# Splitting the first weight load and the last store of an eight-core transformer block, with new instruction orders

## The chip, the cores and the metric

One Trainium2 chip, 8 cores. Each core runs the same program on its own two of the sixteen sequences; nothing is exchanged between cores. The metric is the device time of the slowest core, in microseconds (us), as a median over runs. The engines of a core are named PE (TensorE matmuls, PEld its weight loads), DVE (VectorE), ACT (ScalarE), POOL (GpSimd) and SP (SyncE, which here only issues DMAs). Each has its own queue of instructions, works through it strictly in order, and waits on semaphores.

## The reference

For x of shape 16 x 256 x 256 (sequences, positions, channels), all float32:

```python
x = x + attention(layernorm(x))    # 16 query heads, 4 key/value heads, D=128, causal
x = x + ffn(layernorm(x))          # down( silu(x Wg) * (x Wu) ), hidden 1024
x = x + rwkv_block(layernorm(x))   # time mix (k, v, r projections) and channel mix
x = x + ffn(layernorm(x))          # the same ffn weights again
```

In the attention q and k get a layer norm over D with gain and bias, then a rotary embedding.

## The kernel before

**Products.** A float32 product is made of three PE passes: each operand is held as a rounded part ("hi", made by an ACT copy) and a remainder ("lo", made by a subtraction on DVE or POOL), and `products` (L202) issues hi*hi, hi*lo and lo*hi at L206. So a weight can be used only after its DMA, its ACT copy (`wg_round`, L791) and its subtraction (`wg_rest`, L444 to 448).

**Attention.** Work is cut into eight tasks t, a pair (head group g, sequence s) each: (0,0) (0,1) (1,0) (1,1) (2,0) (3,0) (2,1) (3,1). The weights of a head group are 768 columns (QC = 512 for four query heads, 256 for k and v), in two halves k = 0, 1 of the contraction, each loaded by one DMA of 384 KB (`load_wg`, L516 to 520). A task has three units u: q of row block 0, q of row block 1, and k with v of both. Per unit: `project` on PE (two banks in turn, so that `project` of a unit waits until `normalise` has read the unit two before it), `moment` on DVE (means and variances), `power` and `shift` on POOL, `normalise` on ACT (L832, result qn), then `first`, `second` and `rotate` (the rotary products with tables tabA, tabB and their sum, L412, L426, L441; each on DVE or POOL as the order says), `turnq` (transposes into a bank, L615), `qhi` and `qlo`. `scores`, `maxima`, `exps`, `rinv`, `even`, `turnp`, `phi`, `plo`, `sums`, `ohi`, `olo`, `out` and `add` follow. The tables are made once on DVE (`tables`, L387 to 395) from the DMAs rope and low.

**FFN.** For each of four (layer, sequence) passes n: `fstat`, `froot`, `fxhat`, `fturn`, `fxhi`, `fxlo`, then for eight hidden chunks `up` (24 matmuls), `silu` (ACT), `gate` (DVE), `hhi` (ACT), `hlo` (DVE or POOL) and `down` (12 matmuls for the two row blocks, accumulated over the chunks in the two halves of one bank, ACC). `fadd` (L1126) adds the 128 x 512 bank to x; for n = 2 and 3 SP then stores the sequence with one DMA of 256 KB (L549).

**RWKV.** Per sequence s: `rstat` to `ryhat`, `rturn.s.0`, `rshift`, `diff`, `mix` (DVE, L1155), `mixhi` (ACT, L904), `mixlo` (DVE or POOL, L475), `proj.s.0/1/2`, `floor`, `wexp`, `rtanh`, `gr`, `ge`, `o`, `ohat`, `orest` (L481), `rout`, `yadd` (L1194), `yroot`, `yhat`, `rturn.s.1`, then `key`, `val`, `cr`, `gain`.

**Order.** Nothing is scheduled at run time: four long lists, TENSOR_ORDER, SCALAR_ORDER, GPSIMD_ORDER and VECTOR_ORDER, name the stages of each engine in order, and which list a subtraction or a rotary step stands in decides whether DVE or POOL does it. `warm.n` stands for n bf16 matmuls of 128 x 512 on zeros whose result is not used (L778). SP's order is written out in the code:

```python
load_x(0)
sp.dma_start(ident...); load_wg(0)
sp.dma_start(rope...)
load_x(1); load_wg(1)
sp.dma_start(low...); load_wo(0); load_wg(2); load_wo(1)
# cols, six pieces of the FFN weights, load_wg(3), load_wo(2), load_wo(3)
sp.wait_ge(turned["turnq"], U * NT)   # then seven pieces of RWKV weights
```

Of the kernel before, what the change touches and what calls it, by code (L numbers as in the profile page):

```python
# [90 lines left out]
def stages_of(text):  # L91
# [5 lines left out]
    warm.11 warm.11 turnx.0 warm.2 warm.9 project.0.0 project.0.1 turnx.1 project.0.2 warm.7 project.1.0  # L97
    turnq.0.0 warm.2 project.1.1 warm.5 turnq.0.1 turnq.0.2 project.1.2 scores.0.0 project.2.0 scores.0.1
    turnq.1.0 scores.0.2 project.2.1 turnq.1.1 turnq.1.2 project.2.2 turnp.0.0 scores.1.0 project.3.0 scores.1.1
    sums.0.0 turnp.0.1 turnp.0.2 project.3.1 turnq.2.0 scores.1.2 turnq.2.1 sums.0.1 project.3.2 turnq.2.2  # L100
    project.4.0 scores.2.0 scores.2.1 turnp.1.0 turnp.1.1 turnp.1.2 out.0 scores.2.2 project.4.1 turnq.3.0
    turnq.3.1 turnq.3.2 project.4.2 sums.1.0 sums.1.1 scores.3.0 scores.3.1 turnp.2.0 turnp.2.1 turnp.2.2
    project.5.0 project.5.1 turnq.4.0 scores.3.2 out.1 turnq.4.1 project.5.2 turnq.4.2 sums.2.0 sums.2.1
    scores.4.0 project.6.0 scores.4.1 turnp.3.0 turnp.3.1 turnp.3.2 project.6.1 sums.3.0 out.2 scores.4.2
    turnq.5.0 turnq.5.1 project.6.2 turnq.5.2 project.7.0 sums.3.1 scores.5.0 turnp.4.0 scores.5.1 turnp.4.1
    turnp.4.2 out.3 scores.5.2 turnq.6.0 sums.4.0 sums.4.1 project.7.1 project.7.2 turnq.6.1 turnq.6.2 out.4
    turnp.5.0 turnp.5.1 turnp.5.2 scores.6.0 scores.6.1 sums.5.0 sums.5.1 scores.6.2 turnq.7.0 turnq.7.1
    turnq.7.2 out.5 turnp.6.0 turnp.6.1 scores.7.0 turnp.6.2 scores.7.1 sums.6.0 fturn.0 sums.6.1 up.0.0
    scores.7.2 up.0.1 up.0.2 turnp.7.0 out.6 up.0.3 down.0.0 turnp.7.1 turnp.7.2 sums.7.0 down.0.1 up.0.4
    sums.7.1 up.0.5 out.7 down.0.2 down.0.3 up.0.6 down.0.4 fturn.1 up.0.7 down.0.5 up.1.0 up.1.1 down.0.6  # L110
    down.0.7 up.1.2 up.1.3 down.1.0 down.1.1 rturn.0.0 up.1.4 down.1.2 up.1.5 down.1.3 up.1.6 up.1.7 down.1.4
    down.1.5 proj.0.0 down.1.6 down.1.7 proj.0.1 proj.0.2 rturn.1.0 warm.4.1 rout.0 warm.8.1 proj.1.0 rturn.0.1
    proj.1.1 proj.1.2 key.0.0 key.0.1 key.0.2 rout.1 key.0.3 cr.0 val.0.0 rturn.1.1 val.0.1 val.0.2 val.0.3
    key.1.0 key.1.1 key.1.2 key.1.3 fturn.2 cr.1 up.2.0 up.2.1 up.2.2 val.1.0 val.1.1 up.2.3 up.2.4 val.1.2
    down.2.0 val.1.3 down.2.1 down.2.2 up.2.5 up.2.6 down.2.3 up.2.7 fturn.3 down.2.4 down.2.5 up.3.0 up.3.1
    down.2.6 up.3.2 down.2.7 up.3.3 down.3.0 down.3.1 up.3.4 down.3.2 up.3.5 up.3.6 down.3.3 up.3.7 down.3.4
# [1175 lines left out]
```

## Time and profile before

| | us |
|---|---|
| median of 3 runs | 277.04 (277.04 to 277.18) |
| the profiled execution, its own time | 277.31 |
| its span, first to last instruction, slowest core (core 7) | 275.2 |
| spans of the eight cores | 274.6 to 275.2 |
| PE busy | 259.6 (94%) |
| DVE busy | 206.9 (75%) |
| ACT busy | 192.6 (70%) |
| POOL busy | 126.2 (46%) |

The time of an execution holds some 2.1 us around the span. A row of the timeline gives start, duration, engine, line, operation, output<-inputs, sizes and a count, and in brackets the idle time of the engine before it and what ended that. In a table by stretches each engine has its busy time and number of instructions.

### The profile page before, as it was taken

The page shows a single profiled execution, that of the slowest core. Times are in us where ns is not written, and L with a number is a line of the kernel's source. Part 1 is how long each engine was busy: PE and PEld are TensorE (multiplying, and loading weights), DVE is VectorE, ACT ScalarE, POOL GpSimd, SP SyncE. Part 2 cuts the span into 40 slices and gives each one's busy share as a digit, 9 for nine tenths or more (in the row PEclk, how much of TensorE's full clock was granted, in tenths as well). Part 3 has the DMA queues.
Part 4 walks back from the last instruction along what each step waited for, and adds up shares of the span by engine and source line. Part 5 has one row for each costly group of instructions (what it writes and reads, how often), then busy time and mean ns, then how long its engine had stood idle before and what let it go on. Part 6 is the DMA issues. An engine that isn't in the chain of part 4 may idle for free.

```text
span 275.2 us, 5645 instructions; the slowest of 8 cores (274.6 to 275.2 us)
## 1 busy us (share of the span) xinstructions
PE 259.6 (94%) x1915; PEld 234.6 (85%) x1915; DVE 206.9 (75%) x643; ACT 192.6 (70%) x503; POOL 126.2 (46%) x140
## 2 busy tenths in 40 slices
...
GB/s 154 300 306 319 66 100 4 1 0 2 1 0 80 0 2 1 68 12 0 129 266 107 0 2 0 1 2 0 4 0 0 2 1 2 0 2 0 40 2 38
DMA packets 5292, 13.87 MB, mean 50 GB/s; under 512 B 656, under 2 KB 1936, under 8 KB 5264
## 3 DMA queue, kind: packets, MB, share of 16 engines
...
q8 instruction: 15, 0.25, 0.4%
...
## 4 chain that ended last, share of the span: by engine, by line
PE 71%; ACT 12%; DVE 10%; issue 3%; POOL 2%; ACTq 0%; POOLq 0%
PE bank L206 59%; PE bank L778 4%; PE bank L642 4%; PE bank L615 3%; ACT probs L854 3%; ACT probs L865 3%; ACT qn L832 2%; DVE q_stats L1007 1%; PE bank L573 1%; POOL m L412 1%; ACT qT_hi L808 1%; PE bank L628 1%; DVE mixf L1155 1%; DVE wg_lo L447 1%; DVE q_mv L1012 1%
## 5 line engine op out<-in xcount | busy, mean ns | idle before, releaser
L206 PE MATMUL bank<-xT_hi,fw_hi 128*128 128x256 f32 x128 | 36.5, 286 | 0.3 <-DVE xT_lo L1116 0.3
L206 PE MATMUL bank<-xT_lo,fw_hi 128*128 128x256 f32 x128 | 36.0, 281 | 0.0
L206 PE MATMUL bank<-xT_hi,fw_lo 128*128 128x256 f32 x128 | 36.0, 281 | 0.0
L832 ACT ACTIVATE qn<-bank,minus,rstd 128x128 f32<-128x128 f32 x80 | 31.1, 481 | 4.7 <-POOL minus L961 4.6
L966 POOL TENSOR_TENSOR rstd<-qve,half 128x4 f32<-128x4 f32 (+1 forms) x24 | 24.3, 1011 | 16.5 <-DVE below L1016 16.2
L1122 DVE TENSOR_TENSOR f_h<-f_h,bank 128x256 f32<-128x256 f32 x32 | 13.4, 418 | 22.8 <-ACT f_h L879 22.7
L491 POOL TENSOR_TENSOR f_h_lo<-f_h,f_h_hi 128x256 fp32r<-128x256 f32 x7 | 6.0, 862 | 51.8 <-ACT f_h_hi L884 51.8
L865 ACT ACTIVATE probs<-bank,negmax 128x128 f32<-128x128 f32 (+1 forms) x64 | 26.9, 446 | 1.8 <-DVE negmax L1081 1.7
L206 PE MATMUL bank<-wg_hi,xT_hi 128*128 128x512 f32 (+1 forms) x64 | 23.7, 371 | 1.7 <-ACT qn L832 1.7
L206 PEld LDWEIGHTS bank<-xT_hi,fw_hi 128*128 128x128 f32 x128 | 24.1, 188 | 1.1 <-DVE xT_lo L1116 1.1
L884 ACT CAST f_h_hi<-f_h 128x256 fp32r<-128x256 f32 x32 | 13.0, 407 | 16.1 <-PE bank L206 13.3
L854 ACT ACTIVATE probs<-probs,rinv 128x128 f32<-128x128 f32 (+1 forms) x64 | 24.3, 493 | 0.0
L206 PEld LDWEIGHTS bank<-xT_lo,fw_hi 128*128 128x128 f32 x128 | 24.1, 188 | 0.0
L206 PEld LDWEIGHTS bank<-xT_hi,fw_lo 128*128 128x128 f32 x128 | 24.1, 188 | 0.0
L879 ACT ACTIVATE f_h<-bank 128x256 f32<-128x256 f32 x32 | 12.3, 385 | 16.6 <-PE bank L206 14.3
L206 PE MATMUL bank<-wg_hi,xT_lo 128*128 128x512 f32 (+1 forms) x64 | 22.2, 347 | 0.0
L206 PE MATMUL bank<-wg_lo,xT_hi 128*128 128x512 f32 (+1 forms) x64 | 22.1, 345 | 0.0
L206 PE MATMUL bank<-qT_hi 128*128 128x128 f32 (+1 forms) x64 | 20.2, 316 | 0.0
L426 POOL TENSOR_TENSOR m<-qn,tabB 128x512 f32<-128x512 f32 (+1 forms) x14 | 16.9, 1210 | 5.8 <-ACT qn L832 5.8
L778 PE MATMUL bank<-idle 128*128 128x512 bf16 x59 | 17.9, 461 | 1.3 <-POOL top L982 1.3
L1007 DVE BATCH_NORM_STATS2 q_stats<-bank 128x6 f32<-128x128 f32 x80 | 18.1, 285 | 1.0 <-PE bank L206 1.0
L412 POOL TENSOR_TENSOR m<-qn,tabA 128x512 f32<-128x512 f32 x13 | 17.7, 1374 | 2.4 <-DVE tabC L395 2.4
...
## 6 DMA issues: line engine op xcount, KB each, us to landing
...
```

What stands on the lines that cost most here:

```text
L206: mm = pe.matmul(out, lhs[a], rhs[b], start=first and n == 0, stop=last and n == 2, skip_group_check=True)
L412: eng.tensor_tensor(m1[:, u, 0:n * D].rearrange("p (h d) -> p h d", d=D), qn[:, u, 0:n * D].rearrange("p (h d) -> p h d", d=D), a, ALU.mul ...
L426: eng.tensor_tensor(o[:, :, ::-1, :], q, b, ALU.mult).then_inc(split("second", t, u)[0], 1)
L778: pe.matmul(G[0][:, :] if tail else W[:, :], idle[:, 0:P], idle[:, :], start=True, stop=True, skip_group_check=True)
L832: a = act.activation(qn[:, u, h * D:(h + 1) * D], bank[:, at:at + D], ACT.Identity, scale=rstd[:, u, h:h + 1], bias=minus[:, u, h:h + 1])
L854: a = act.activation(pr, pr, ACT.Copy, scale=rinv[:, b * REP + h:b * REP + h + 1])
L865: a = act.activation(probs[:, u, h * keys:(h + 1) * keys], bank[:, h * keys:(h + 1) * keys], ACT.Exp, bias=negmax[:, r:r + 1], accum_out=r ...
L879: act.activation(f_h[:, t % 2, :], G[t % 2][:, 0:SEQ], ACT.Silu).then_inc(silu, 1)
L884: act.copy(f_hs[0][:, d % 2, :], f_h[:, d % 2, :]).then_inc(h_hi, 1)
L966: pool.tensor_tensor(rstd[:, u, 0:n], qve[:, u, 0:n], half[:, 0:n], ALU.pow).then_inc(rstd_ready, 1)
L1007: a = dve.bn_stats(q_stats[:, u, h, :], bank[:, at:at + D])
L1122: dve.tensor_tensor(h, h, G[t % 2][:, SEQ:2 * SEQ], ALU.mult).then_inc(h_made, 1)
```

## The change

1. **First head group in four pieces.** The load of group 0 is four DMAs: for k = 0, 1 the 512 q columns (256 KB each) into `wg_loaded`, then for k = 0, 1 the 256 k/v columns (128 KB each), which share one semaphore. `wghi.0.k` and `wglo.0.k` handle 512 columns; new stages `kvhi.k` (ACT) and `kvlo.k` (POOL) handle the other 256. `project.0.2` alone waits for `kvlo`.
2. **Last FFN pass by row blocks.** For n = 3 the two row blocks accumulate in two banks, `last_down` counts each block's last product, `fadd.3` is two additions of 128 x 256, and SP stores each block by a DMA of 128 KB. The other sequence is stored as before.
3. **Orders.** All four lists are new. Warm matmuls at the start: 11, 5, 2, 7, 9 and later 2, where there were 11, 11, 2, 9, 7, 2, 5.

```diff
 def load_wg(g):
     for k in range(NK):
-        sp.dma_start(wg_raw[:, g % WG_BUFS, k, :], w_group[k, g]).then_inc(wg_loaded[g % WG_BUFS][k], 16)
+        if g == 0:
+            sp.dma_start(wg_raw[:, 0, k, 0:QC], w_group[k, 0, :, 0:QC]).then_inc(wg_loaded[0][k], 16)
+        else:
+            sp.dma_start(wg_raw[:, g % WG_BUFS, k, :], w_group[k, g]).then_inc(wg_loaded[g % WG_BUFS][k], 16)
+    if g == 0:
+        for k in range(NK):
+            sp.dma_start(wg_raw[:, 0, k, QC:GW], w_group[k, 0, :, QC:GW]).then_inc(kv_loaded, 16)
...
+    if g == 0 and u == 2:
+        for k in range(NK):
+            pe.wait_ge(*split("kvlo", k))
...
+def kv_round(k, _):
+    act.wait_ge(kv_loaded, NK * 16)
+    act.copy(wg[0][:, 0, k, QC:GW], wg_raw[:, 0, k, QC:GW]).then_inc(kv_hi, 1)
...
+    if n == LAST_FFN and d == 0:
+        pe.wait_ge(*release(BANK_USES[-len(R)]))
     for b in range(NB):
-        mm = products(pe, ACC[:, b * HID:(b + 1) * HID], ..., down_of(d), d == 0 and b == 0, d == NF - 1)
-    mm.then_inc(down, 1)
+        o = LAST_ACC[b] if n == LAST_FFN else ACC[:, b * HID:(b + 1) * HID]
+        mm = products(pe, o, ..., down_of(d), d == 0 and (b == 0 or n == LAST_FFN), d == NF - 1)
+        if n == LAST_FFN and d == NF - 1:
+            mm.then_inc(last_down, 1)
+    if n < LAST_FFN or d < NF - 1:
+        mm.then_inc(down, 1)
...
+    if n == LAST_FFN:
+        for b in range(NB):
+            dve.wait_ge(last_down, b + 1)
+            dve.tensor_tensor(rows(n % 2, b), LAST_ACC[b], rows(n % 2, b), ALU.add).then_inc(f_added, 1)
+        return
...
-for s in range(NSEQ):
-    sp.wait_ge(f_added, NSEQ + s + 1)
-    sp.dma_start(out[s]..., x[:, s * NB:(s + 1) * NB, :]).then_inc(stored, 16)
+sp.wait_ge(f_added, NSEQ + 1)
+sp.dma_start(out[0]..., x[:, 0:NB, :]).then_inc(stored, 16)
+for b in range(NB):
+    sp.wait_ge(f_added, NSEQ + b + 2)
+    sp.dma_start(out[1, b * P:(b + 1) * P, :], x[:, NB + b, :]).then_inc(stored, 16)
```

Starts of the new lists (PE, ACT, POOL, DVE), as far as the prediction speaks of them:

```
PE   warm.11 warm.5 turnx.0 warm.2 warm.7 project.0.0 project.0.1 project.0.2 turnx.1 warm.9 project.1.0
     turnq.0.0 turnq.0.1 project.1.1 turnq.0.2 project.1.2 scores.0.0 scores.0.1 project.2.0
ACT  wghi.0.0 wghi.0.1 xhi.0 kvhi.0 kvhi.1 normalise.0.0 wghi.1.0 wghi.1.1 wohi.0 xhi.1 normalise.0.1 vhi.0
     wohi.1 wghi.2.0 normalise.0.2 qhi.0.0 fwhi.0 fwhi.1 qhi.0.1 normalise.1.0 qhi.0.2 fwhi.2 fwhi.3 wghi.2.1
     normalise.1.1 exps.0.0
POOL lnroot.0 kvlo.1 kvlo.0 power.0.0 shift.0.0 lnroot.1 power.0.1 shift.0.1 first.0.0 power.0.2 shift.0.2
     rotate.0.1 power.1.0 shift.1.0 rotate.0.2 wglo.1.1 power.1.1 shift.1.1
DVE  lnstat.0 lnx.0 wglo.0.0 wglo.0.1 xlo.0 moment.0.0 lnstat.1 moment.0.1 scaled lnx.1 tables.1 tables.0
     moment.0.2 xlo.1 second.0.0 vlo.0 rotate.0.0 second.0.1 first.0.1 moment.1.0
```

where the lists before began

```
PE   warm.11 warm.11 turnx.0 warm.2 warm.9 project.0.0 project.0.1 turnx.1 project.0.2 warm.7 project.1.0
     turnq.0.0 warm.2 project.1.1 warm.5 turnq.0.1 turnq.0.2 project.1.2 scores.0.0 project.2.0 scores.0.1
ACT  wghi.0.0 wghi.0.1 xhi.0 wghi.1.0 wghi.1.1 normalise.0.0 xhi.1 normalise.0.1 wohi.0 wohi.1 fwhi.0 vhi.0
     wghi.2.0 normalise.0.2 qhi.0.0 wghi.2.1 fwhi.1 normalise.1.0
POOL lnroot.0 lnroot.1 power.0.0 shift.0.0 power.0.1 shift.0.1 first.0.0 first.0.1 power.0.2 shift.0.2
DVE  lnstat.0 lnx.0 wglo.0.0 wglo.0.1 xlo.0 lnstat.1 moment.0.0 wglo.1.0 scaled lnx.1 moment.0.1 tables.1
     tables.0 second.0.0 moment.0.2 xlo.1
```

In the RWKV stage PE goes from `rturn.1.0 warm.4 rout.0 warm.8 proj.1.0 rturn.0.1 proj.1.1 proj.1.2 key.0.0` to `rturn.1.0 warm.8 rout.0 proj.1.0 proj.1.1 rturn.0.1 warm.4 proj.1.2 key.0.0`, and DVE from `diff.1.0 orest.0 mix.1.0 mix.1.1 yadd.0 mix.1.2 yhat.0 floor.1 diff.0.1 mix.0.3` to `diff.1.0 mix.1.0 orest.0 mixlo.1.0 mix.1.1 yadd.0 mix.1.2 yhat.0 floor.1 mixlo.1.2 diff.0.1 mix.0.3` (`mixlo.1.0` and `mixlo.1.2` were on POOL). At the end of the attention `fwhi.4` and `wohi.3` move on ACT to just before `exps.6.0`, and `wolo.3` goes from DVE to POOL, ahead of `rotate.7.2`.

## Rows read from the trace of the kernel before

**Rows 1.** Stretches of the slowest core: us, busy PE PEld DVE ACT POOL, clock, DMA

```profile
12.00:20.00 8.00, 4.81 (x22) 3.68 (x21) 7.33 (x38) 4.18 (x9) 3.90 (x5) 0.81 0.99 301
20.00:30.00 10.00, 9.75 (x43) 5.88 (x42) 8.46 (x38) 8.53 (x15) 7.69 (x8) 0.81 0.83 275
...
22.00:23.00 1.00, 1.00 (x4) 0.43 (x3) 0.96 (x6) 0.87 (x1) 1.00 (x1) 0.50 1.10 270
...
30.00:40.00 10.00, 9.42 (x71) 8.36 (x69) 9.59 (x36) 9.27 (x28) 9.32 (x9) 1.00 0.25 80
40.00:60.00 20.00, 18.82 (x131) 16.39 (x129) 19.08 (x73) 20.00 (x62) 17.25 (x21) 1.00 0.01 2
60.00:90.00 30.00, 29.72 (x223) 27.42 (x221) 26.85 (x95) 27.18 (x86) 25.28 (x26) 1.00 0.06 19
...
180.00:210.00 30.00, 26.40 (x209) 24.15 (x208) 26.83 (x77) 19.23 (x44) 11.52 (x15) 1.00 0.01 1
```

**Rows 2.** Timeline of PE, 0 to 32 us

```profile
1.31 7.59 PE L778 MATMUL bank<-idle 128*128 128x512 bf16 x22 [1.31 <-POOL top L982]
...
11.36 0.58 PE L206 MATMUL bank<-wg_hi,xT_hi 128*128 128x512 f32 x1
...
18.41 0.58 PE L206 MATMUL bank<-wg_hi,xT_hi 128*128 128x256 f32 x1 [1.50 <-ACT qn L832]
...
21.15 3.00 PE L778 MATMUL bank<-idle 128*128 128x512 bf16 x7
...
27.26 0.50 PE L206 MATMUL bank<-wg_hi,xT_hi 128*128 128x512 f32 x1 [0.25 <-ACT qn L832]
```

**Rows 3.** Timeline of ACT, 0 to 45 us

```profile
8.73 0.83 ACT L791 CAST wg_hi<-wg_raw 128x768 fp32r<-128x768 f32 x1 [0.22 <-DMA wg_raw<-w_group]
...
14.12 0.83 ACT L791 CAST wg_hi<-wg_raw 128x768 fp32r<-128x768 f32 x1 [0.88 <-DMA wg_raw<-w_group]
16.85 1.51 ACT L832 ACTIVATE qn<-bank,minus,rstd 128x128 f32<-128x128 f32 x4 [1.90 <-POOL minus L961]
...
26.40 0.81 ACT L832 ACTIVATE qn<-bank,minus,rstd 128x128 f32<-128x128 f32 x2 [1.10 <-POOL minus L961]
```

**Rows 4.** Timeline of DVE, 0 to 32 us

```profile
10.47 0.69 DVE L1053 TENSOR_TENSOR xT_lo<-bank,xT_hi 128x512 fp32r<-128x512 f32 x1
...
14.63 0.95 DVE L447 TENSOR_TENSOR wg_lo<-wg_raw,wg_hi 128x768 fp32r<-128x768 f32 x1
```

**Rows 5.** Timeline of POOL, two stretches

```profile
21.79 3.02 POOL L412 TENSOR_TENSOR m<-qn,tabA 128x512 f32<-128x512 f32 x2 [2.40 <-DVE tabC L395]
...
55.36 1.84 POOL L447 TENSOR_TENSOR wg_lo<-wg_raw,wg_hi 128x768 fp32r<-128x768 f32 x1
```

**Rows 6.** RWKV stage, timeline of DVE

```profile
198.12 2.14 DVE L1155 SCALAR_TENSOR_TENSOR mixf<-yh,cols,hT 128x256 f32<-128x256 f32 x4
200.19 0.68 DVE L1194 SCALAR_TENSOR_TENSOR y<-bank,y 128x512 f32<-128x512 f32 x1
```

**Rows 7.** RWKV stage, timeline of PE

```profile
203.80 0.67 PE L573 MATMUL bank<-ident,yh 128*128 128x128 f32 x4 [1.03 <-DVE yh L1038]
207.66 0.35 PE L206 MATMUL bank<-mix_hi,rw_hi 128*128 128x256 f32 x1 [0.36 <-DVE mix_lo L475]
```

**Rows 8.** The end of the program, timeline of all engines

```profile
268.37 0.42 DVE L1122 TENSOR_TENSOR f_h<-f_h,bank 128x256 f32<-128x256 f32 x1 [0.93 <-ACT f_h L879]
...
271.36 0.69 DVE L1126 TENSOR_TENSOR x<-bank,x 128x512 f32<-128x512 f32 x1 [1.07 <-PE bank L206]
272.08 0.40 SPq L549 DMA_DIRECT2D out<-x  x1
```

**Rows 9.** The end in quarters of a microsecond; the last column is GB/s

```profile
273.25:273.50 0.25, 0.00 (x0) 0.00 (x0) 0.00 (x0) 0.00 (x0) 0.00 (x0) 1.00 1.01 344
```

**Rows 10.** Span and mean granted clock of single cores

```profile
core 0: 274.8 us, clock 1.000
...
core 2: 275.0 us, clock 0.985
```

More of the change, by code:

```diff
@@ L49 @@
 NT = len(ORDER)
-SHARED = ("wglo", "wolo", "fwlo", "rwlo", "mixlo", "orest", "klo", "hlo", "diff", "xyadd", "tables", "first",
+SHARED = ("kvlo", "wglo", "wolo", "fwlo", "rwlo", "mixlo", "orest", "klo", "hlo", "diff", "xyadd", "tables", "first",
           "second", "biased", "rotate")
@@ L96 @@
 TENSOR_ORDER = stages_of("""
[L97 to L116, printed above, removed]
@@ L143 @@
+    silu.3.5 hhi.3.4 hhi.3.5 silu.3.6 silu.3.7 hhi.3.6 hhi.3.7
 """)
 GPSIMD_ORDER = stages_of("""
[L145 to L148 removed]
@@ L154 @@
-    rotate.7.1 second.7.2 rotate.7.2 fwlo.2 fwlo.4 froot.0 hlo.0.0 fwlo.3 hlo.0.1 rwlo.0 hlo.0.3 froot.1
-    rroot.0.0 rroot.0.1 hlo.1.2 hlo.1.6 mixlo.0.1 mixlo.0.2 rroot.1.0 mixlo.1.0 mixlo.1.1 yroot.0 rroot.1.1
-    mixlo.1.2 orest.1 yroot.1 diff.1.1 froot.2 hlo.2.2 froot.3 hlo.3.2
+    lnroot.0 kvlo.1 kvlo.0 power.0.0 shift.0.0 lnroot.1 power.0.1 shift.0.1 first.0.0 power.0.2 shift.0.2
+    rotate.0.1 power.1.0 shift.1.0 rotate.0.2 wglo.1.1 power.1.1 shift.1.1 rotate.1.0 power.1.2 shift.1.2
```

163 lines of the change are left out of this document (95 added, 68 removed).

## The prediction

> **What bounds the kernel now.** I read the busy time by stretches first. From 60 us on PE is all but full (29.72 of 30 us), so there only PE's own work counts. Before that it is not. In 12 to 30 us DMA is full (share 0.99 and 0.83), PE idle or on warm matmuls, and from 40 to 60 us ACT is busy 20.00 of 20 us, while PE has gaps. One later stretch, 180 to 210 us, has PE at 26.4 of 30 [rows 1]. Then I read the start engine by engine. The second half of the first weights lands at 8.7 us, its copy and subtraction take 0.83 and about 1 us, and `project.0.0` starts at 11.36 [rows 2 to 4]. `project.0.2` waits for `normalise.0.0` until 18.41, `project.1.1` for `normalise.0.2` until 27.26 [rows 2]. Behind the second stands a chain DVE tables, two POOL products of 3.02 us, `power.0.2`, ACT [rows 5]. The chain of waits says the same: DVE and POOL hold the path to 38 us, ACT to 62, PE almost alone afterwards, broken at 192 to 207 us by the layer norms of the RWKV stage [rows 6, 7]. The end is last product, one addition of 0.69 us, one issue, one store [rows 8].
>
> PE's real work is the same after the change. What can change is how late PE gets into its full stretch, the RWKV break, and the end.
>
> **Part 1, the first weights.** Ahead of the last q piece there are 256 KB less to load (2 x 384 KB become 2 x 256 KB; x and ident stay). At the 301 GB/s of the full stretch [rows 1] that is 0.85 us. The copy shrinks from 768 to 512 columns: 0.83 to 0.55 us, in proportion. The subtraction, 0.95 us for 768 [rows 4], becomes 0.67, as the 0.69 of the 512-wide `xlo` right behind it confirms: 0.28 less. Sum 0.85 + 0.28 + 0.28 = 1.4 us. PE must be free too: with 16 instead of 22 warm matmuls ahead of the first transposes and 9 behind them at 0.22 us each, it is at about 10.0 us. So `project.0.0` starts at 10.0, 1.35 us earlier. Bounds: 0.5 us if the landing does not move at all (only the two widths count), 1.6 if it moves with more than the rate.
>
> The pieces of k and v cost two copies of 0.28 us on ACT and two subtractions on POOL, each a third of the 1.84 us of 768 columns [rows 5], 1.2 us in all. ACT has idled there (1.90 us before `normalise.0.0`) [rows 3] and POOL waits for the first moments, so both are covered; without that cover `power.0.0` would be 1.2 us later. The new wait of `project.0.2` on them ends long before its wait for `normalise.0.0`. SP issues two DMAs more, 0.4 us each, as the one issue of [rows 8]; rope, x1 and the rest are issued 0.8 us later, but the DMA engines are full then, and they land in the same order behind the same bytes: nothing.
>
> **Part 2, the start in its new order.** Take t0 as the end of `moment.0.0` on DVE: 14.7 us before (its next instruction starts at 14.63 [rows 4]), 13.35 after. DVE then does `lnstat.1` (1.2 us, done before t0 in the old order) instead of `wglo.1.0` (0.87), and the tables end at t0+7.35 where they ended at t0+6.95. But only one POOL product of 1.5 us, not two of 3.02 [rows 5], stands before `power.0.2`. So that comes 1.1 us earlier against t0, 2.4 us in all.
>
> ACT decides what is left of this. It now does `wghi.1.0` and `wghi.1.1`, 2 x 0.83 us, after `normalise.0.0`; before they filled idle time (0.88 us still idle at 14.12) [rows 3]. From `normalise.0.0` to 40 us ACT had idled 0.6 us to 20 us, 1.5 in 20 to 30 and 0.7 in 30 to 40 [rows 1], 2.8 us. From then to 62 us it is full, so PE's gaps there end as early as ACT does. The sum for ACT: start 1.35 earlier, 1.67 more work behind it, 2.8 us of old idle gone, new idle back. I walk the new list for that: it waits 0.65 us for `turnx.1`, which is now behind `project.0.2`, and 0 to 1.3 us for `turnq.0.0`, plus a few tenths. I take 1.3 us. Gain 1.35 - 1.67 + 2.8 - 1.3 = **1.2 us**, with bounds 0.2 (new idle 2.4) and 2.0 (new idle 0.5).
>
> The clock enters here. In the core of these rows it was granted at half, 1.2 GHz, for some 7 us: 0.81 on average in each of two stretches of 8 and 10 us, 0.50 at 22 us [rows 1]. It fell while PE sat mostly idle ahead of `project.0.2` (the last 1.50 us of it in the row), and `project.0.2` and 7 warm matmuls (3.00 us) ran in it [rows 2]. Now PE idles from 13 to 17 us in one piece, so the fall is as likely, and 9 warm matmuls stand ahead of `project.1.0`. At 0.43 us each they cost 3.9 instead of 2.0 us. That is the upper half of the 0 to 1.3 us above. Yet core 0, at full clock throughout, had a span of 274.8 us, core 2, with the longest loss, 275.0 [rows 10], so the clock was not on the path before.
>
> **Part 3, attention.** Between 62 and 130 us PE is full and the work equal: 0. At its end `fwhi.4` and `wohi.3` (1.06 us each) now stand right ahead of `exps.6.0`; wohi.3 was already in that stretch, and ACT had 0.5 us idle before it. `wolo.3` takes 2.4 instead of 1.2 us on POOL, ahead of `out.5` and `rotate.7.2`; by its queue it ends at about 133 us, where `out.5` began. PE waits there about 1.1 us in all, on ACT and DVE, before and after. I take 0.1 us lost, bounds -0.3 and +0.6. SP's wait on the last `turnq` moves by some 2.9 us of `out.5`; the RWKV weights are not read for 10 us more: nothing.
>
> **Part 4, RWKV break.** The chain from `fadd.1` goes over `mix`, `yadd.0` (200.19), `yhat.0`, `rturn.0.1` (203.80) and `mix.0.3` to `key.0.0` (207.66) [rows 6, 7]. DVE now does `mixlo.1.0` (0.7 us) before `yadd.0`, and `orest.0`, for which `rout.0` waits, only after `mix.1.0` (0.9 us). Before, four `mix` halves of 2.14 us stood ahead of `yadd.0`, running beside POOL's subtractions. Walking it, `rout.0` ends at 200.3 instead of 199.5 and `yadd.0` starts 0.3 us later; `mixlo.1.2`, 0.7 us ahead of `diff.0.1`, adds some 0.15. The warm matmuls fit in the gap. I take **0.45 us lost**, bounds 0.2 gained and 1.0 lost (both subtractions on the path in full).
>
> **Part 5, the end.** The wait for the second bank is on a tanh 30 us earlier: free. The first block's product ends 0.35 us before the last; its addition of 128 x 256 takes some 0.42 us (a gate of that shape [rows 8]) and is done when the second block is. So the last addition ends 0.27 us earlier than the one of 0.69. SP is still issuing the first block's store (0.40 us), which holds the second back to a start about 0.2 us earlier than 272.08. The last 128 KB of the 256 KB stream at 344 GB/s [rows 9] behind the first: with the first block's data already moved, 0.38 us less. Sum **0.55 us**, bounds 0.2 (two DMAs hinder each other's completion) and 0.8. The Trainium skill (DMA: Bandwidth & Descriptors, Bandwidth) says to batch DMAs to 1 MiB or more for 75% of the peak, which speaks against both splits. By the page's fitted 2.0 us plus bytes over 436 GB/s for one DMA, halving a store saves 0.3 us of data, and the part would be 0.5 us.
>
> **Sum.** 1.2 - 0.1 - 0.45 + 0.55 = 1.2; with 0.15 us for further gaps of PE in 40 to 62 us that close with the earlier POOL work, 1.35 us. The profiled execution took 277.31 us, 0.27 above the median of the runs. 277.31 - 1.35 = 275.96; against the median, 277.04 - 1.35 = 275.7 us.
>
> **The rivals.**
> *ACT eats the start.* Its 1.67 us of moved copies and a low clock in the nine warm matmuls bring the new idle to 2.4 us or more. For it: ACT is full from 40 us on [rows 1]. Against: the 2.8 us of old idle. Then 277.04 - 0.1 + 0.1 + 0.45 - 0.55 = 276.9. Chance 0.20.
> *Everything fits.* New idle on ACT 0.5 us, the RWKV chain as before. For it: two POOL products on the path become one. Then 2.0 + 0.55 = 2.55 less, 274.5. Chance 0.20.
> *The landing stays.* If the first landings are set by how slowly the first DMAs start and not by bytes, the first weights gain only 0.55 us for the widths. Then 277.04 - (1.35 - 0.85) = 276.5. Chance 0.06. This is the rival in which the change does not do what it says.
> *POOL holds the start: slower.* POOL takes `wglo.1.1` and `wglo.2.0`, 1.84 us each [rows 5], ahead of `power.1.1` and `power.2.1`; it was busy 9.32 of 10 us from 30 to 40 [rows 1]. By my walk `wglo.1.1` ends 0.4 us before `power.1.1` is due. If it starts over 0.4 us late, each further delay goes straight into `normalise.1.1` and `project.2.0`; at 1.84 us it turns the gain of 1.2 at the start into 0.6 lost, and 277.04 + 0.6 + 0.1 + 0.45 - 0.55 = 277.6. The Trainium skill (SBUF — State Buffer, two separate sides) says that a DVE operation with two SBUF inputs and a POOL operation exclude each other for a whole instruction, which would make such a delay likelier. Chance 0.08.
> Forecast 0.46.
>
> **How the numbers follow.** 275.7 is the likeliest case; its own range is 275.0 to 276.4. The range 274.3 to 277.0 takes in "everything fits" with its margin and "ACT eats the start", and leaves out the slower case and the outer tails. 0.2%, 0.55 us, is about what a measurement of this kernel can tell from no change, so faster is below 276.5: the forecast, "everything fits", and half of the landing case with a small part of the ACT case, 0.46 + 0.20 + 0.03 + 0.06 = 0.75. Same 0.17. Slower 0.08.
>
> **What the profile would show.** `project.0.0` at about 10.0 us; `project.0.2` at 17; `project.1.1` at 25 to 28 and `scores.0.0` near 31.9 (33.3 before); ACT's idle from `normalise.0.0` to 40 us about 1.3 us; PE's first full stretch 1.2 us earlier; `key.0.0` 0.45 us further behind `fadd.1` than the 16.2 us before; from the last product to the end of the span 3.4 instead of 3.9 us. It is wrong if `project.0.0` starts after 10.8, if ACT idles over 2.4 us, if `power.1.1` starts late behind `wglo.1.1`, or if RWKV's break grows by over 1 us.

## The result, and the profile after

The changed kernel takes 273.98 us (median of 4 runs, 273.79 to 274.16) against 277.11 (277.04 to 277.29, 4 runs) of the kernel before on the same chip. The ratio is 0.9886, 95% interval 0.9869 to 0.9903: 3.1 us faster. The forecast was 275.7, the range 274.3 to 277.0. The direction was right, the size was not: less than half of it was foreseen, and the result lies just outside the range. The profiled execution took 274.09 us, with spans of 270.7 to 272.3 us.

The stretches of core 7, in the columns of [rows 1]:

```profile
12.00:20.00 8.00, 4.74 (x22) 4.15 (x21) 7.58 (x42) 3.90 (x7) 3.95 (x5) 0.81 0.99 286
20.00:30.00 10.00, 8.02 (x45) 5.36 (x43) 9.81 (x37) 9.18 (x19) 6.53 (x8) 0.99 0.95 306
30.00:40.00 10.00, 9.68 (x67) 8.33 (x67) 9.77 (x40) 10.00 (x27) 7.62 (x10) 1.00 0.23 82
40.00:60.00 20.00, 19.17 (x131) 16.40 (x131) 18.21 (x79) 20.00 (x65) 18.56 (x20) 1.00 0.01 2
```

DVE is busy 9.81 of 10 us from 20 to 30 (8.46 before), and ACT reaches its full stretch at 30 instead of 40 us. The timeline of PE, 9 to 32 us, answers to [rows 2]:

```profile
10.46 0.50 PE L205 MATMUL bank<-wg_hi,xT_hi 128*128 128x512 f32 x1 [0.52 <-DVE xT_lo L1083]
16.75 0.48 PE L205 MATMUL bank<-wg_hi,xT_hi 128*128 128x256 f32 x1 [3.26 <-ACT qn L862]
20.23 2.15 PE L803 MATMUL bank<-idle 128*128 128x512 bf16 x9
22.59 0.47 PE L205 MATMUL bank<-wg_hi,xT_hi 128*128 128x512 f32 x1 [0.21 <-ACT qn L862]
26.63 0.66 PE L634 MATMUL bank<-ident,m 128*128 128x128 f32 x4 [1.13 <-POOL m L444]
27.04 0.48 PE L205 MATMUL bank<-wg_hi,xT_hi 128*128 128x512 f32 x1
```

The nine warm matmuls took 2.15 us, not the 3.9 feared. The clock did fall behind the 3.26 us of idle PE: the products of `project.0.2` start 0.21 us apart, those of the same size in `project.1.2` 0.12. It was back before the warm matmuls. The timeline of ACT, the same stretch, answers to [rows 3], the timeline of POOL to [rows 5]:

```profile
8.46 0.62 ACT L817 CAST wg_hi<-wg_raw 128x512 fp32r<-128x512 f32 x1 [1.45 <-DMA wg_raw<-w_group]
15.19 1.50 ACT L862 ACTIVATE qn<-bank,minus,rstd 128x128 f32<-128x128 f32 x4 [5.02 <-POOL minus L991]
16.58 1.57 ACT L817 CAST wg_hi<-wg_raw 128x768 fp32r<-128x768 f32 x2
20.47 0.59 ACT L838 CAST xT_hi<-bank 128x512 fp32r<-128x512 f32 x1 [1.37 <-PE bank L589]
28.41 1.50 ACT L862 ACTIVATE qn<-bank,minus,rstd 128x128 f32<-128x128 f32 x4 [0.35 <-POOL minus L991]
```

```profile
13.80 1.01 POOL L996 TENSOR_TENSOR rstd<-qve,half 128x4 f32<-128x4 f32 x1 [2.12 <-DVE below L1046]
21.09 1.27 POOL L415 TENSOR_TENSOR m<-qn,tabA 128x512 f32<-128x512 f32 x1 [2.48 <-DVE tabC L398]
28.95 1.82 POOL L450 TENSOR_TENSOR wg_lo<-wg_raw,wg_hi 128x768 fp32r<-128x768 f32 x1
31.00 1.02 POOL L996 TENSOR_TENSOR rstd<-qve,half 128x4 f32<-128x4 f32 x1 [0.23 <-DVE below L1046]
```

The first POOL row is `power.0.0`. It lasts 1.01 us. Before, on the same core, it lasted 1.68:

```profile
14.79 1.68 POOL L966 TENSOR_TENSOR rstd<-qve,half 128x4 f32<-128x4 f32 x1 [1.27 <-DVE below L1016]
```

In the changed kernel `wglo.1.1` ends at 30.77, ahead of `power.1.1` at 31.00. The RWKV stage on PE answers to [rows 7]:

```profile
202.47 0.67 PE L589 MATMUL bank<-ident,yh 128*128 128x128 f32 x4 [0.72 <-DVE yh L1068]
206.32 0.36 PE L205 MATMUL bank<-mix_hi,rw_hi 128*128 128x256 f32 x1 [0.76 <-DVE mix_lo L483]
```

The end, timeline of DVE and of SP, and its quarters, answers to [rows 8, 9]:

```profile
269.23 0.78 DVE L1158 TENSOR_TENSOR x<-bank,x 128x256 f32<-128x256 f32 x2 [0.71 <-PE bank L205]
269.68 0.82 SPq L565 DMA_DIRECT2D out<-x  x2
```

```profile
270.50:270.75 0.25, 0.00 (x0) 0.00 (x0) 0.00 (x0) 0.00 (x0) 0.00 (x0) 1.00 0.82 287
...
271.25:271.50 0.25, 0.00 (x0) 0.00 (x0) 0.00 (x0) 0.00 (x0) 0.00 (x0) 1.00 0.62 209
```

**Where the 3.2 us of span come from.** Each entry is the mean over the eight cores of the profiled execution, in us. Core 7 alone shows less at the start, because its first x landed late in this execution: its first statistics on DVE begin at 4.38 us, before at 3.39.

| stretch | before | after | difference |
|---|---|---|---|
| start to `project.0.0` | 11.34 | 9.77 | -1.57 |
| `project.0.0` to `scores.0.0` | 21.78 | 21.05 | -0.73 |
| `scores.0.0` to the end of `add.7` | 132.09 | 132.37 | +0.28 |
| `add.7` to `fadd.1` | 26.69 | 26.73 | +0.04 |
| `fadd.1` to `key.0.0` | 15.47 | 15.67 | +0.20 |
| `key.0.0` to the end of the last product | 63.72 | 63.20 | -0.52 |
| last product to the end of the last addition | 0.73 | 0.46 | -0.27 |
| last addition to the end of the span | 3.06 | 2.38 | -0.68 |
| sum | 274.88 | 271.63 | -3.25 |

### The profile page after: what moved, and what is told of

It is laid out like the page before. It is cut to its first block, busy times and chain, and to the rows that moved or that the text cites. A ratio compares the mean times of both kernels' runs of the same rounds, so it can differ in the third digit from the quotient of the medians.

```text
span 272.3 us, 5631 instructions; the slowest of 8 cores (270.7 to 272.3 us)
## 1 busy us (share of the span) xinstructions
PE 256.6 (94%) x1904; PEld 233.2 (86%) x1904; DVE 203.7 (75%) x637; ACT 190.0 (70%) x503; POOL 134.8 (49%) x149
## 4 chain that ended last, share of the span: by engine, by line
PE 67%; DVE 12%; ACT 6%; POOL 6%; issue 5%; DMA 2%; SPq 0%; POOLq 0%; DVEq 0%; ACTq 0%
PE bank L205 59%; PE bank L661 3%; PE bank L634 3%; DMA wg_raw<-w_group 2%; DVE q_stats L1037 2%; ACT probs L884 1%; POOL rstd L996 1%; PE bank L589 1%; POOL m L444 1%; ACT qn L862 1%; DVE m L429 1%; PE bank L647 1%; ACT probs L895 1%; DVE q_mv L1042 1%; POOL m L415 1%
## 5 line engine op out<-in xcount | busy, mean ns | idle before, releaser
L996 POOL TENSOR_TENSOR rstd<-qve,half 128x4 f32<-128x4 f32 (+1 forms) x24 | 25.6, 1065 | 14.3 <-DVE below L1046 14.3
L499 POOL TENSOR_TENSOR f_h_lo<-f_h,f_h_hi 128x256 fp32r<-128x256 f32 x10 | 8.0, 802 | 46.1 <-ACT f_h_hi L914 46.1
L205 PEld LDWEIGHTS bank<-wg_hi,xT_hi 128*128 128x128 f32 x64 | 12.5, 196 | 8.3 <-ACT qn L862 6.2
L1083 DVE TENSOR_TENSOR pT_lo<-bank,pT_hi 128x512 fp32r<-128x512 f32 x24 | 16.0, 684 | 4.3 <-ACT pT_hi L838 4.3
L444 POOL TENSOR_TENSOR m<-m 128x512 f32<-128x512 f32 (+1 forms) x15 | 16.5, 1101 | 4.9 <-DVE m L429 2.6
```

Of the source, the lines that this page charges most:

```text
L205: mm = pe.matmul(out, lhs[a], rhs[b], start=first and n == 0, stop=last and n == 2, skip_group_check=True)
L444: eng.tensor_tensor(m1[:, u, 0:n], m1[:, u, 0:n], m2[:, u, 0:n], ALU.add).then_inc(split("rotate", t, u)[0], 1)
L996: pool.tensor_tensor(rstd[:, u, 0:n], qve[:, u, 0:n], half[:, 0:n], ALU.pow).then_inc(rstd_ready, 1)
L1083: dve.tensor_tensor(lo, turn_bank(use)[:, 0:width], hi.bitcast(F32), ALU.subtract).then_inc(turned_lo[use[0]], 1)
```

## Experiments

Sixteen kernels ran, in jobs of two or four. In each job the kernel before ran beside them: 277.48, 277.42, 277.56, 277.49 and 278.10 us in order. "Start landmarks" are means over the eight cores, of a profiled execution each.

### The three parts alone

*e1_tail_only*: the kernel before with the two additions and two stores of the end. *e2_orders_only*: the four new lists, old load, old end. *e3_load_only*: the four pieces of the first weights in the old lists (`kvhi` behind `xhi.0`, `kvlo` behind `lnroot.0`; 5 and 7 warm matmuls at the start, as in the new list). *e4_no_tail*: the changed kernel with the old end.

```diff
-LAST_FFN = 2 * NSEQ - 1
+LAST_FFN = 99                      # e2, e3, e4: old end
...
-sp.dma_start(wg_raw[:, 0, k, 0:QC], ...); then the two k/v pieces
+sp.dma_start(wg_raw[:, g % WG_BUFS, k, :], w_group[k, g])   # e1, e2: old load
```

> The kernel before with the last FFN pass, addition and store by row blocks alone, orders and loads as before. Theory A (the end is worth what the two profiles show: the second block's addition ends 0.3 us earlier behind the last product, and from there to the end of the span 2.3 instead of 3.1 us): 1.0 to 1.1 us faster than before, 276.0 to 276.1. Rival B (the prediction's size: 0.55 us; the rest of the profile's difference is the spread of a store's completion): 276.5 to 276.6.

> The kernel after with the first weights in two pieces of 384 KB again and the end in one bank, one addition and one store: only the four orders are new. Theory A (the orders give the start its shorter chain behind the tables, about 1 us, and spare the two waits of the last two FFN passes on xT_lo, 0.5 us; RWKV loses 0.2 us): 275.8, and PE's stretch from key.0.0 to the last product 63.2 us where it was 63.7. Rival B (the orders only pay together with the early first weights, since ACT is full from 40 us on): 276.5 to 277.1.

> The kernel before with the first weights in four pieces alone, with their copies on ACT behind xhi.0 and their subtractions on POOL behind lnroot.0, and 16 and 9 warm matmuls where there were 22 and 11, so that PE is free in time; all else in the old order. Theory A (1.3 to 1.5 us earlier at project.0.0, and the old chain over DVE carries it through to PE's full stretch): 275.7 to 276.0. Rival B (the wait for x1, rope and low, or ACT's full stretch, takes it back): 276.7 to 277.1, with project.0.0 early and the first addition to x of the attention not.

> The kernel after with the last FFN pass in one bank, one addition and one store of 256 KB again. Theory A (the end is worth 1.0 to 1.1 us here too): 275.0 to 275.1, and DVE's last addition to the end of the span 3.1 us again. Rival B (0.55 us): 274.5.

Measured against the kernel before: e1 276.97 us, ratio 0.9982 (0.9971 to 0.9992). e2 277.45, 0.9993 (0.9983 to 1.0003). e3 277.05, 0.9980 (0.9969 to 0.9991). e4 274.68, 0.9903 (0.9890 to 0.9915).

The end alone gives 0.5 us in time, rival B's size. Orders alone give nothing, the load split alone gives 0.5 (rival B in both), and both together give 2.8 us; e4's 274.68 is nearer to rival B than to theory A. The kernel before, e2, e3 and e4 have the same end and differ in orders and load alone. **So the two only pay together.** The landmarks say why; `lnstat.1` is the DVE stage that waits for the second sequence's x:

| kernel | `project.0.0` | `lnstat.1` begins | `normalise.0.0` | `xlo.1` ends | `scores.0.0` | `add.7` ends | time |
|---|---|---|---|---|---|---|---|
| before | 11.34 | 11.40 | 16.75 | 23.88 | 33.12 | 165.21 | 277.11 |
| e2 orders | 11.44 | 14.88 | 16.42 | 23.71 | 32.74 | 165.40 | 277.45 |
| e3 load | 9.88 | 11.69 | 16.54 | 23.68 | 33.09 | 164.91 | 277.05 |
| after | 9.77 | 12.97 | 14.51 | 21.80 | 30.82 | 163.19 | 273.98 |

In e3 the first product comes 1.46 us earlier, close to what the forecast had for it (1.35), and 0.2 us of it is left at `normalise.0.0`. DVE, timeline of core 7 in e3:

```profile
9.48 0.68 DVE L1082 TENSOR_TENSOR xT_lo<-bank,xT_hi 128x512 fp32r<-128x512 f32 x1
12.32 0.42 DVE L1056 BATCH_NORM_STATS2 ln_stats<-x 128x6 f32<-128x256 f32 x1 [2.16 <-issue]
```

DVE idles 2.16 us in `lnstat.1` until x1 lands (at 12.29 us on this core), with `moment.0.0` queued behind it. From there DVE is full, 12.0 us to the end of `xlo.1` (12.5 before). The new list puts `moment.0.0` first and needs 10.33 us from there to the end of `xlo.1`, in e2 and in the changed kernel alike: it starts with the first product's statistics (13.38 in e2, 11.47 after) and not with x1. Before, DVE started early and had a longer list; in e2 it starts 2 us later and has a shorter one, and the two cancel. Only with an early first product does the short list pay.

### One entry of the new lists put back

*e5_lnstat_back* and *e6_product_back*, both from the changed kernel:

```diff
-DVE  xlo.0 moment.0.0 lnstat.1 moment.0.1
+DVE  xlo.0 lnstat.1 moment.0.0 moment.0.1        # e5
-POOL first.0.0 power.0.2        DVE second.0.1 first.0.1 moment.1.0
+POOL first.0.0 first.0.1 power.0.2   DVE second.0.1 moment.1.0   # e6
```

> The changed kernel with one pair of stages swapped back on DVE: lnstat.1, which waits for the second sequence's x, stands ahead of moment.0.0 again. Theory A: x1's landing (about 12.3 us in the kernel with the load split alone, where DVE sat idle 2.16 us for it) was what held the old start; the swap back makes moment.0.0 end 1.2 us later (about 14.9 instead of 13.6 on core 7), project.0.2 comes 1.2 us later after project.0.0 (7.5 instead of 6.3 us), and the time is 274.9 to 275.3. Rival B: the start has slack behind this point (ACT idles 1.4 us more at turnx.1), so the time stays within 0.3 us of 274.0.

> The changed kernel with first.0.1 moved back to POOL, ahead of power.0.2, as in the old lists (one product of 128x512 more, 1.5 us). Theory A: the second part of the gain is that only one POOL product stands between the tables and power.0.2; then normalise.0.2 comes about 1 us later (25.3 instead of 24.3 on core 7), and the time is 274.5 to 275.0. Rival B: ACT and DVE have enough other work there, the time stays within 0.3 us of 274.0.

e5: 275.47 us, ratio 0.9922 (0.9907 to 0.9938). `normalise.0.0` comes at 15.68 instead of 14.51 and `scores.0.0` at 31.85 instead of 30.82. On cores 0 to 3, whose mean granted clock was 0.987 to 0.994, the last addition ends 0.67 us later (269.90 against 269.23); cores 4 to 7 had 0.969 to 0.974 in that profile and are left out of this one figure. Theory A on its place; the cost is some 0.7 us by the trace and 1.0 by the ratios, less than the 1.2 expected.

e6: 274.63 us, ratio 0.9897 (0.9884 to 0.9910), `scores.0.0` 0.73 us later, `add.7` 0.71. That is theory A in the trace. In time the ratio says 0.3 us and its interval overlaps that of the changed kernel, so the cost is shown by the landmarks and not by the time. ACT now waits for POOL ahead of `normalise.0.2`, timeline of core 2:

```profile
25.43 0.81 ACT L862 ACTIVATE qn<-bank,minus,rstd 128x128 f32<-128x128 f32 x2 [1.33 <-POOL minus L991]
```

### The same entries opened in the old lists

All with the load split and the old end. *e7*: `moment.0.0` ahead of `lnstat.1` on DVE. *e8*: also `first.0.1` from POOL to DVE. *e9*: also `lnroot.1` on POOL behind `shift.0.0`. *e15*: the old lists as in e3, with x1 issued right behind the two q pieces. *e16*: as e15, with `wglo.1.0` behind `xlo.1` on DVE.

```diff
-DVE  xlo.0 lnstat.1 moment.0.0 wglo.1.0           SP  load_wg(0) [q, kv], rope, load_x(1)
+DVE  xlo.0 moment.0.0 lnstat.1 wglo.1.0  # e7-e9  SP  load_wg(0) [q], load_x(1), [kv], rope  # e15, e16
-POOL lnroot.0 kvlo.1 kvlo.0 lnroot.1 power.0.0 shift.0.0
+POOL lnroot.0 kvlo.1 kvlo.0 power.0.0 shift.0.0 lnroot.1   # e9
```

> The old orders with the load split (277.05 in the run before), and on DVE moment.0.0 ahead of lnstat.1. Theory A: project.0.2 comes 1.3 us earlier after project.0.0 (6.9 instead of 8.2 us), but the tables still follow x1's landing and two POOL products follow the tables, so project.1.1 and the end stay: 276.6 to 277.1. Rival B: this one wait was the whole lock, the time falls by 1.2 us to about 275.8.

> The same as e7_old_moment_first, and first.0.1 moved from POOL to DVE, as the new lists have it. Theory A: with both locks open the old orders pass on most of the earlier first product: 275.8 to 276.3. Rival B: the other entries of the old lists (ACT's first copies of the second group's weights ahead of normalise.0.0, the PE order) hold it as well, and it stays within 0.3 us of 277.0.

> The kernel with the old orders, the load split, moment.0.0 first on DVE and first.0.1 on DVE (277.4 and project.0.2 8.8 us behind project.0.0 in the run before), and on POOL lnroot.1 behind shift.0.0 instead of ahead of power.0.0. In that run POOL sat in lnroot.1, waiting for lnstat.1 on DVE, before it could start power.0.0, so the swap on DVE had opened nothing. Theory A: three entries together were the lock (DVE's lnstat.1, POOL's lnroot.1, the product on POOL); project.0.2 now comes about 7.2 us behind project.0.0 (then ACT's two copies of the second group's weights, which end near 15.4 us, hold it), and the time is 275.8 to 276.4. Rival B: the old ACT and PE orders hold the rest; project.0.2 comes earlier, but the time stays within 0.3 us of 277.2.

> The old orders with the load split, and the second sequence's x (256 KB) issued right behind the two q pieces instead of behind the k and v pieces and rope. Theory A: DVE's chain in the old lists starts when x1 lands; lnstat.1 now starts at about 10.3 instead of 11.7 us, and though wglo.1.0 then waits for ACT's copy of the second group's weights (0.5 to 1 us), xlo.1 ends 0.5 to 1 us earlier (22.8 to 23.2 against 23.7), and the time falls to 276.2 to 276.7. Rival B: the landings of the later weights, in front of ACT, are the lock: xlo.1 moves but scores.0.0 stays at 33.1 and the time at 277.0 to 277.4.

> As e15_x1_early, and wglo.1.0 on DVE behind xlo.1, so that DVE does not wait for the second group's weights. Theory A: moment.0.0 starts at 11.5 as in the changed kernel, xlo.1 ends at about 21.8 to 22.0, scores.0.0 begins 1 to 2 us earlier than 33.1, the time is 275.4 to 276.4. Rival B: xlo.1 ends at 22 but scores.0.0 stays at 33.1, 277.0 to 277.4.

| kernel | `normalise.0.0` | `project.0.2` | `xlo.1` ends | `scores.0.0` | time | ratio |
|---|---|---|---|---|---|---|
| e3 | 16.54 | 18.10 | 23.68 | 33.09 | 277.05 | 0.9980 (0.9969 to 0.9991) |
| e7 | 17.00 | 18.56 | 24.01 | 33.26 | 277.00 | 0.9979 (0.9969 to 0.9989) |
| e8 | 16.85 | 18.41 | 23.82 | 33.14 | 277.38 | 0.9988 (0.9962 to 1.0014) |
| e9 | 15.23 | 17.01 | 24.09 | 33.26 | 277.90 | 1.0016 (1.0006 to 1.0025) |
| e15 | 15.09 | 16.65 | 22.92 | 33.06 | 277.79 | 0.9996 (0.9971 to 1.0020) |
| e16 | 14.85 | 16.40 | 22.74 | 32.83 | 277.30 | 0.9987 (0.9960 to 1.0015) |

In time, my theory A missed in e8, e9, e15 and e16, and rival B's "no change" held, if read by the ratios (the kernel before was at 278.10 us in the job of e15 and e16, and e9 is even 0.16% slower). In e7 theory A got the end right and the place wrong. In e7 and e8 the swap on DVE opened nothing, because POOL still had `lnroot.1` ahead of `power.0.0` and waited for DVE there. In e9 `normalise.0.0` is 1.3 us earlier, but PE has `turnx.1`, which needs x1's norm, ahead of `project.0.2` (core 2):

```profile
16.94 1.11 PE L588 MATMUL bank<-ident,f_xhat 128*128 128x128 f32 x4 [3.53 <-DVE f_xhat L1067]
```

In e16 `project.0.2` is 1.7 us earlier than in e3 and the end of `xlo.1` 0.9, and then `normalise.0.2` is held by POOL's two products, while ACT had itself waited for the first FFN weights ahead of it (core 3, POOL and ACT):

```profile
20.33 3.01 POOL L416 TENSOR_TENSOR m<-qn,tabA 128x512 f32<-128x512 f32 x2 [2.40 <-DVE tabC L399]
22.36 1.06 ACT L826 CAST fw_hi<-fw_raw 128x1024 fp32r<-128x1024 f32 x1 [0.95 <-DMA fw_raw<-w_ffn]
25.27 0.81 ACT L859 ACTIVATE qn<-bank,minus,rstd 128x128 f32<-128x128 f32 x2 [0.85 <-POOL minus L988]
```

So the old lists hold the start at several places. Opening one, two or three of them moved landmarks by 1 to 2 us up to the next hold, left `scores.0.0` within 0.3 us of its place, and gave nothing in the time.

### The new start in front of the old lists

*e13_new_start*: load split and new lists up to about 30 us, then the old lists, old end.

```diff
 PE  ... project.1.2 scores.0.0 scores.0.1 project.2.0 scores.0.2    # new up to here
-turnq.1.0 turnq.1.1 project.2.1 turnp.0.0 turnq.1.2 ...
+turnq.1.0 project.2.1 turnq.1.1 turnq.1.2 project.2.2 turnp.0.0 ... # old from here
```

> The load split, the four new lists up to about 30 us (PE to scores.0.2, ACT to exps.0.0 and normalise.1.2, POOL to power.1.2, DVE to vlo.1), and behind that the old lists in their old order, with the old end. Theory A: the start lists are what lets the load split pay: scores.0.0 begins at 30.8 us as in the changed kernel (33.1 before), and the gain reaches the end; without the new end (0.7) and the earlier fturn (0.5) that is 275.2 us, within 0.4. Rival B: the later lists are needed to keep it (the old ones give the gain back by 60 us, where ACT is full): scores.0.0 at 30.8, but the time 276.3 or more.

Measured: 281.25 us, ratio 1.0135 (1.0115 to 1.0155). `scores.0.0` is at 30.89 us, as in the changed kernel. But `add.7` ends at 169.00, 5.8 us later, and much of the loss lies just behind the seam (core 7, PE):

```profile
44.87 0.58 PE L203 MATMUL bank<-wg_hi,xT_hi 128*128 128x256 f32 x1 [2.98 <-ACT qn L858]
```

The start lists deliver the start; a rest that was not made for them gives it back and more. Rival B foresaw the direction (276.3 or more), neither theory this size. It does not tell how much of the later lists is needed, because the seam is a cost of its own.

### A subtraction beside POOL

*e14_sub_later*: the kernel before, one stage moved on DVE.

```diff
-DVE  lnstat.1 moment.0.0 wglo.1.0 scaled ... moment.0.2 xlo.1 vlo.0
+DVE  lnstat.1 moment.0.0 scaled ... moment.0.2 xlo.1 wglo.1.0 vlo.0
```

> The kernel before with one stage moved: wglo.1.0 on DVE stands behind xlo.1 instead of right behind moment.0.0. Theory A: the subtraction of 768 columns beside it is what makes POOL's first power.0.0 last 1.68 instead of 1.01 us; it now lasts 1.0 to 1.1, normalise.0.0 and project.0.2 come 0.6 us earlier against project.0.0 (6.3 instead of 6.96 us), the tables end 0.87 earlier; in time at most 0.5 us of it arrives, 276.9 to 277.3. Rival B: the length of power.0.0 comes from waiting inside it for something else, it stays at 1.6 or more and project.0.2 stays at 6.9.

Measured: 277.34 us, ratio 0.9993 (0.9980 to 1.0007). `power.0.0`, timeline of POOL, core 7:

```profile
14.53 1.01 POOL L966 TENSOR_TENSOR rstd<-qve,half 128x4 f32<-128x4 f32 x1 [1.13 <-DVE below L1016]
```

It lasts 1.01 us (1.01 to 1.14 over the cores), where it was 1.67 or 1.68 on every core before. `project.0.2` follows `project.0.0` by 6.40 instead of 6.96 us. Theory A on the mechanism; `scores.0.0` stays at 33.15, as above, so the time does not move.

e15 shows the same inside one kernel, because there the subtraction waits for ACT and starts now before, now after `power.0.0`. On cores 1, 3 and 5 it starts first, and `power.0.0` lasts 1.93, 1.65 and 1.83 us. On the other five `power.0.0` starts first and lasts 1.01 us. Core 3 and core 7, POOL:

```profile
13.26 1.65 POOL L993 TENSOR_TENSOR rstd<-qve,half 128x4 f32<-128x4 f32 x1 [0.64 <-DVE below L1043]
13.38 1.01 POOL L993 TENSOR_TENSOR rstd<-qve,half 128x4 f32<-128x4 f32 x1 [0.41 <-DVE below L1043]
```

On core 7 the subtraction begins 0.38 us into `power.0.0` and still takes its usual 0.96 us:

```profile
13.76 0.96 DVE L451 TENSOR_TENSOR wg_lo<-wg_raw,wg_hi 128x768 fp32r<-128x768 f32 x1 [0.46 <-ACT wg_hi L814]
```

So here the operation on POOL was held up by the subtraction, and not the other way round.

### FFN, end and RWKV in the changed kernel

*e10_turns_late*: `fturn.2` and `fturn.3` again 12 products ahead of `up.2.0` and `up.3.0` (in the traces an `up` is 12 products and a `down` 6, half of what the description of the kernel says). *e11_one_store*: both additions, then one store of 256 KB. *e12_rwkv_back*: `mixlo.1.0` and `mixlo.1.2` on POOL, `orest.0` ahead of `mix.1.0`.

```diff
-cr.1 fturn.2 key.1.3 val.1.0 val.1.1 up.2.0
+cr.1 key.1.3 val.1.0 fturn.2 val.1.1 up.2.0                # e10
-down.2.2 fturn.3 down.2.3 up.2.6 down.2.4 up.2.7 down.2.5 up.3.0
+down.2.2 down.2.3 up.2.6 up.2.7 fturn.3 down.2.4 down.2.5 up.3.0
-for b in range(NB): sp.wait_ge(f_added, NSEQ + b + 2); sp.dma_start(out[1, b * P:(b + 1) * P, :], ...)
+sp.wait_ge(f_added, NSEQ + NB + 1); sp.dma_start(out[1]..., x[:, NB:2 * NB, :])   # e11
-DVE diff.1.0 mix.1.0 orest.0 mixlo.1.0 mix.1.1 ... floor.1 mixlo.1.2 diff.0.1
+DVE diff.1.0 orest.0 mix.1.0 mix.1.1 ... floor.1 diff.0.1                          # e12
```

> The changed kernel with fturn.2 and fturn.3 on PE again only 12 products (1.4 us) ahead of up.2.0 and up.3.0, as in the old order. Theory A: the chain ACT xT_hi, DVE xT_lo takes longer than these 12 products, so PE waits some 0.25 us twice; from the first product of key.0 to the last product 0.45 us longer, the time 274.4. Rival B: those gaps are an artefact of how matmul ends are recorded, the time is 274.0 within 0.15 us.

> The changed kernel with two banks and two additions at the end, but one store of 256 KB after both. Theory A: the smaller second store brings 0.4 us and more of the end's gain, the halved addition 0.27: the time is 274.4 to 274.6. Rival B: the addition's 0.27 us is all there is, one store is as fast as two: 274.0 within 0.15 us.

> The changed kernel with mixlo.1.0 and mixlo.1.2 back on POOL and orest.0 ahead of mix.1.0 on DVE. Theory A: the new RWKV order costs what it showed between fadd.1 and key.0.0, 0.2 us; the time falls to 273.8. Rival B: forecast size, 0.45 us: 273.5. Rival C: slower, as POOL's two subtractions now run beside DVE's and hold mix.1.1 or proj.1.2: 274.3.

e10: 275.50 us, ratio 0.9927 (0.9915 to 0.9939). Both theories missed: from `key.0.0` to the last product it takes 64.75 us, 1.55 more. PE, core 7:

```profile
230.37 0.28 PE L205 MATMUL bank<-rw_hi,ss_lo 128*128 128x256 f32 x1
230.63 0.39 PE L205 MATMUL bank<-xT_hi,fw_hi 128*128 128x256 f32 x1
...
250.20 0.38 PE L205 MATMUL bank<-fw_hi,f_h_hi 128*128 128x256 f32 x1 [1.03 <-DVE f_h_lo L499]
```

Products of this shape start every 0.12 us. At `up.2.0` the distance is 0.26, and the next one 0.22: 0.24 us lost, which the idle column does not show. In the changed kernel the same place reads

```profile
231.21 0.28 PE L205 MATMUL bank<-rw_hi,ss_lo 128*128 128x256 f32 x1
231.33 0.28 PE L205 MATMUL bank<-xT_hi,fw_hi 128*128 128x256 f32 x1
```

and in the kernel before the loss of 0.24 to 0.26 us stood at both places. At `up.2.0` it read

```profile
229.60 0.28 PE L206 MATMUL bank<-rw_hi,mix_lo 128*128 128x256 f32 x1
229.87 0.39 PE L206 MATMUL bank<-xT_hi,fw_hi 128*128 128x256 f32 x1
```

Two such losses account for the 0.52 us gained in this stretch. It takes 63.18 to 63.23 us on every core of the changed kernel and 63.63 to 63.81 before. The first half of e10 brought one of them back. The second half did not test `up.3.0`: this edit also moves `up.2.7`, and PE now waits for `hlo.2.5`, 1.03 us by the idle column and 1.20 by the starts (248.88 to 250.20), a loss of the edit's own.

e11: 274.23 us, ratio 0.9881 (0.9866 to 0.9895); from the last addition to the end of the span 2.79 us against 2.38. e12, in the same job, is at 273.94. In time that is 0.3 us against e12, with overlapping intervals, and between the two theories. In the trace the second store is worth 0.4 us, and other kernels bear this out: from the last addition to the end of the span, the six with two stores (after, e1, e5, e6, e10, e12) take 2.37 to 2.55 us, the twelve with one (before, e11 and the rest) 2.60 to 3.14, on average 0.39 more.

e12: 273.94 us, ratio 0.9870 (0.9856 to 0.9885). `fadd.1` to `key.0.0` takes 15.49 instead of 15.67 us, theory A's 0.2; the time is the same as that of the changed kernel, within what a run can tell. The landmark repeats well: 15.66 to 15.68 in the six kernels with the new lists from there on and the load split (after, e4, e5, e6, e10, e11). So the 0.18 us of e12 is shown in the trace. But the load split moves the same stretch too, by 0.27 us and with either sign: 15.20 in e3 against 15.47 before, 15.67 after against 15.39 in e2. Why it does is open.

## Why the forecast fell short, step by step

- **First weights** (term 1.35 of `project.0.0`): measured 1.57 over the cores, and 1.46 in e3 with the old lists. Held, 0.2 us short.
- **The start in its new order** (1.2 us at the end of ACT's stretch): this is the step that failed first. It let ACT start 1.35 us earlier, as the first product does. But `normalise.0.0` came 2.24 us earlier (16.75 to 14.51). That is the 1.57 us of the first product and the 0.67 us of `power.0.0`, which I took at its old length. With 2.24 in my own sum, and ACT's measured idle of 1.7 us behind `normalise.0.0` (1.3 forecast), it is 2.24 - 1.67 + 2.8 - 1.7 = 1.7 us. Measured up to `add.7` are 2.02 us, against 1.25 forecast for the same stretch (1.2 - 0.1 + 0.15). The attention behind `scores.0.0` lost 0.28 us where I took 0.1. So `scores.0.0` came 2.3 us earlier and my sum, corrected, says 1.7; the 0.6 between is open. The lower bound of this term was also added up wrongly: 1.35 - 1.67 + 2.8 - 2.4 is 0.1, not 0.2.
- **The rule on POOL and DVE.** The profile before showed 1.68 us for an operation on 4 columns, with DVE's `wglo.1.0` (0.95 us, both inputs in SBUF) beside it. The Trainium skill (SBUF — State Buffer, two separate sides) says such a pair exclude each other for a whole instruction. I used the rule only for a rival on the slow side. e14, and e15 on the cores where the subtraction starts first, agree with it and show that it spoke for the change: 0.67 us were already being paid, on the path, and the new list takes the subtraction away. Where the operation on 4 columns starts first (e15, core 7) the subtraction was not held, 0.96 us, so that half of the rule is not borne out for this pair.
- **"Nothing" for the two extra DMAs.** x1 is issued at 4.08 instead of 3.13 us, and I priced this at nothing. It landed at 11.36 us after and 11.31 before (means over the cores), so the landing did stay. What I missed is that with an early first product it is late: in the old list `moment.0.0` stands behind it. In the new lists `lnstat.1` no longer waits. In the old ones x1's landing is where DVE's full chain begins (e3), the first of the holds that leave the load split alone almost nothing. The forecast gave the parts as a sum of independent terms; e1 to e4 show that these two are not.
- **FFN** (term 0): 0.52 us gained. I counted PE's work as equal and full and did not compare the distance of `fturn` from `up` in the two lists. The two waits of 0.24 to 0.26 us (e10) were too short to appear as idle time.
- **RWKV** (0.45 lost): 0.20 by the trace; e12 puts 0.18 on the three entries that it moves back. Mis-sized.
- **End** (0.55): measured 0.27 for the addition, as forecast, and 0.68 behind it. Of that the second store is 0.4 (e11 and the groups there), where I had 0.28 left after the held-back issue (0.55 - 0.27). The rest is spread: kernels with one store have 2.6 to 3.1 us there without any edit that bears on it, and the kernel before, with 3.06, is near the upper end. Alone, the end gave 0.5 us in time, so this term was about right.
- **The sum.** In the span, 3.25 us were gained where 1.35 were forecast. Of the 1.9 us between, 0.77 lie in the start and attention, 0.52 in the FFN, 0.21 around RWKV and 0.40 at the end. None of the four signs of being wrong that the forecast named appeared; all of them looked for a smaller gain.
- **The rivals.** "ACT eats the start": its idle was 1.7 us, not 2.4. "POOL holds the start": `wglo.1.1` ended 0.23 us ahead of `power.1.1`, which began at 30.31 us where it had begun at 30.39 (means over the cores). "The landing stays": refuted by e3. "Everything fits", 274.5, was nearest, in part by luck: it wanted 0.5 us of idle on ACT, and there were 1.7. The one POOL product instead of two on the path, which spoke for it, is worth 0.7 us by the trace (e6).

What stays open: which smallest part of the new lists lets the load split pay. Three entries of DVE, POOL and PE are necessary or at work (e5, e6, e9), none of those tried suffices, and e13 could not settle the later part. ACT's two copies behind `normalise.0.0` and PE's `project.0.2` ahead of `turnx.1` were not put back alone.
